# A routed block on one core: the second tile list worked in falling order, and the first tiles' copies, squares, alignments and sets reordered

## What was changed

The second list is worked in falling order: `owners`, row numbers, shares and flags are written reversed, so that the empty tiles come first and expert 0 comes last. Empty tile j takes rows of its own (`strays`), not tokens 0 to 127 each time. The flags stand on the last tile of each expert (now its first in order) and on some tiles behind it; empty tiles have none. ScalarE copies the inputs of tiles 0, 1 and 2 ahead of or between squares, tile 4's input ahead of the load of Exp's table, and runs all late squares in one row; it loads Sqrt's table ahead of them. TensorE inverts the first shares behind tile 1 and not behind tile 0, aligns tiles 24 to 31 behind tile 2 and not behind tile 3. VectorE takes the first shares inside `place_choices`, lays the sets in two halves, and does `ids` ahead of `own_tiles`; `invert` waits for each half on its own.

```diff
@@ -247,6 +247,7 @@
         padpos = sb("pad_places", [P, LAST])
+        strays = sb("empty_tile_rows", [P, JB])
         padhot = waves[:, 0:LAST * P // 2].bitcast(BF16).rearrange("p (e n) -> p e n", e=LAST)
...
@@ -454,7 +455,7 @@
 
-        CONSTS = 15
+        CONSTS = 16
         WARM = 10
...
@@ -464,8 +465,8 @@
         AR = len(RING)
-        SQUARED = [[], [16, 17], [18, 19], [20, 21, 22, 23], [24, 25, 26, 27, 28, 29, 30, 31]]
-        ALIGNED = [[], [22, 23], [], [24, 25, 26, 27, 28, 29, 30, 31]]
+        EARLY_SQUARES, MORE_SQUARES, LATE_SQUARES = range(TB, TB + 4), range(TB + 4, TB + 6), range(TB + 6, NT)
+        ALIGNED = [[], [22, 23], [24, 25, 26, 27, 28, 29, 30, 31]]
         LATE = (4, 5, 2, 3, 4, 5, 4, 5, 6, 4, 5, 6, 4, 5, 6, 4)
...
@@ -603,6 +604,8 @@
             nc.gpsimd.iota(whole[:, :], [[P, TB]], base=P - 1, channel_multiplier=0,
+                           allow_small_or_imprecise_dtypes=True).then_inc(s_const, 1)
+            nc.gpsimd.iota(strays[:, :], [[-P, JB]], base=P * (JB - 1), channel_multiplier=1,
                            allow_small_or_imprecise_dtypes=True).then_inc(s_const, 1)
...
@@ -1240,6 +1243,7 @@
                 ln[0] += 1
+                first_shares()
                 counts = more.rearrange("p (e m) -> p e m", e=E)
...
@@ -1266,7 +1270,7 @@
                 lnk(v.tensor_scalar(owner, owner, float(E - 1), None, ALU.min))
-                v.tensor_copy(owners[:, FA:NSEQ], owner[0:1, :]).then_inc(s_own, 1)
+                v.tensor_copy(owners[:, FA:NSEQ], owner[0:1, ::-1]).then_inc(s_own, 1)
 
...
@@ -1275,15 +1279,14 @@
                 lnk(v.tensor_scalar(crossing, crossing, float(4 * P), -float(GONE), ALU.is_ge, ALU.mult))
-                lnk(v.tensor_tensor(crossing, crossing, lastt[0:1, :], ALU.add))
+                lnk(v.scalar_tensor_tensor(crossing, crossing, -1.0, lastt[0:1, :], ALU.add, ALU.add))
                 along = spread(tiles[0:1, 0:1], [[1, JB], [0, E]])
                 lnk(v.tensor_reduce(marks, one, AX.X, ALU.max))
-                lnk(v.tensor_tensor(one, along, spread(tbeg[0:1, 0:1], [[0, JB], [1, E]]), ALU.is_equal))
+                lnk(v.tensor_tensor(one, along, spread(lastt[0:1, 0:1], [[0, JB], [1, E]]), ALU.is_equal))
                 lnk(v.tensor_reduce(owner[0:1, :], one, AX.X, ALU.max))
                 lnk(v.tensor_tensor(marks, marks, owner[0:1, :], ALU.max))
-                lnk(v.scalar_tensor_tensor(marks, tiles[0:1, :], tend[0:1, E - 1:E], marks, ALU.is_ge, ALU.max))
-                v.tensor_scalar(flags, marks, 16.0, None, ALU.mult).then_inc(s_mark, 1)
+                v.tensor_scalar(flags[:, ::-1], marks, 16.0, None, ALU.mult).then_inc(s_mark, 1)
 
...
@@ -1297,19 +1300,18 @@
 
-            def lay_members():
-
-                for g in (2, 3):
-                    v.wait_ge(s_out[g], 16)
-                    v.wait_ge(s_rows[g], 16 * (GT if g == GB - 1 else 1))
-                v.wait_ge(s_sq, TB)
-                lnk(v.tensor_tensor(sets[:, :, 0, :], spread(partf[:, 0, 0:1], [[1, KB], [0, JB]]),
-                                    spread(tiles[:, 0:1], [[0, KB], [1, JB]]), ALU.is_equal))
-
-            def lay_numbers():
-
-                v.tensor_tensor(sets[:, :, 1, :], sets[:, :, 0, :], spread(numbers[:, 0:1], [[1, KB], [0, JB]]),
-                                ALU.mult).then_inc(s_numl, 1)
+            def lay_sets(h):
+
+                if h == 0:
+                    for g in (2, 3):
+                        v.wait_ge(s_out[g], 16)
+                        v.wait_ge(s_rows[g], 16 * (GT if g == GB - 1 else 1))
+                    v.wait_ge(s_sq, TB)
+                n, i0 = KB // 2, h * KB // 2
+                lnk(v.tensor_tensor(sets[:, i0:i0 + n, 0, :], spread(partf[:, 0, i0:i0 + 1], [[1, n], [0, JB]]),
+                                    spread(tiles[:, 0:1], [[0, n], [1, JB]]), ALU.is_equal))
+                v.tensor_tensor(sets[:, i0:i0 + n, 1, :], sets[:, i0:i0 + n, 0, :],
+                                spread(numbers[:, i0:i0 + 1], [[1, n], [0, JB]]), ALU.mult).then_inc(s_numl, 1)
 
...
@@ -1327,23 +1329,22 @@
                                 spread(tiles[:, 0:1], [[0, E], [1, JB]]), ALU.is_equal)
-                lnk(v.tensor_scalar(padset[:, E, :], tiles[:, :], tend[:, E - 1:E], None, ALU.is_ge))
-                v.tensor_scalar(padset[:, :, :], padset[:, :, :], lane[:, 0:1], None, ALU.mult).then_inc(s_oneh, 1)
+                lnk(v.scalar_tensor_tensor(padset[:, E, :], tiles[:, :], tend[:, E - 1:E], strays[:, :], ALU.is_ge, ALU.mult))
+                v.tensor_scalar(padset[:, 0:E, :], padset[:, 0:E, :], lane[:, 0:1], None, ALU.mult).then_inc(s_oneh, 1)
 
                 codes_ = psum[:, 7, JB:2 * JB]
-                later = owner
-                v.wait_ge(s_own, 2)
+                later = slotf[:, 0:JB]
                 lnk(v.tensor_scalar(later, codes_, 0.0, float(B * T), ALU.is_lt, ALU.mult))
                 lnk(v.tensor_tensor(later, later, codes_, ALU.add))
-                ins = v.tensor_copy(rows_ids[:, FA:NSEQ], later)
+                ins = v.tensor_copy(rows_ids[:, FA:NSEQ], later[:, ::-1])
                 for h in range(2):
-                    ins = v.tensor_scalar(hids[:, h:h + 1], later[:, JB - 1:JB], 2.0, float(h), ALU.mult, ALU.add)
+                    ins = v.tensor_scalar(hids[:, h:h + 1], later[:, 0:1], 2.0, float(h), ALU.mult, ALU.add)
                 ins.then_inc(s_ids, 1)
-                lnk(v.tensor_copy(kinds, bass.AP(psum[:, 7, 0:1].tensor, psum[:, 7, 0:1].offset,
-                                                 [psum[:, 7, 0:1].ap[0], [2 * JB, K], [1, JB]])))
+                lastj = psum[:, 7, JB - 1:JB]
+                lnk(v.tensor_copy(kinds, bass.AP(lastj.tensor, lastj.offset, [lastj.ap[0], [2 * JB, K], [-1, JB]])))
 
...
@@ -1397,20 +1398,19 @@
                 add_context(t)
-            first_shares()
             place_choices()
             lay_lanes(0)
+            scales(1)
             lay_lanes(1)
-            scales(1)
-            lay_members()
             pairs_of(1)
-            lay_numbers()
+            lay_sets(0)
+            lay_sets(1)
             pads()
+            ids()
             own_tiles()
-            ids()
             mark_tiles()
...
@@ -1691,20 +1691,32 @@
             copy_in(0)
-            for n in range(NSEQ):
-                if n + 1 < NSEQ:
+            copy_in(1)
+            for t in EARLY_SQUARES:
+                squares(t)
+            copy_in(2)
+            nc.scalar.activation(gates[:, 0:1], eps[:, :], ACT.Sqrt)
+            for t in MORE_SQUARES:
+                squares(t)
+            copy_out(0)
+            copy_out(1)
+            copy_in(3)
+            copy_out(2)
+            for t in LATE_SQUARES:
+                squares(t)
+            root(1)
+            copy_in(4)
+            nc.scalar.activation(gates[:, 0:1], eps[:, :], ACT.Exp)
+            shares(1)
+            copy_out(3)
+            copy_in(5)
+            act.wait_ge(s_pair, 2)
+            act.dma_start(x1_d[T:2 * T, C:RW].rearrange("(t p) k -> p t k", p=P),
+                          pairs[:, TB:2 * TB, :]).then_inc(s_sto[1], 16)
+            for n in range(4, NSEQ):
+                if n > 4 and n + 1 < NSEQ:
                     copy_in(n + 1)
-                for t in SQUARED[n] if n < len(SQUARED) else []:
-                    squares(t)
-                if n == len(SQUARED) - 1:
-                    root(1)
                 copy_out(n)
-                if n == len(SQUARED) - 1:
-                    shares(1)
-                if n == len(SQUARED):
-                    act.wait_ge(s_pair, 2)
-                    act.dma_start(x1_d[T:2 * T, C:RW].rearrange("(t p) k -> p t k", p=P),
-                                  pairs[:, TB:2 * TB, :]).then_inc(s_sto[1], 16)
 
...
@@ -1965,6 +1977,8 @@
                     k = i // TB % K
+                    if i == KB // 2:
+                        pe.wait_ge(s_numl, 3)
                     both = sets[:, i, ::-1, :] if k else sets[:, i, :, :]
...
@@ -2044,11 +2058,12 @@
                     count()
+                if n == 1:
                     invert_first_shares()
                         align(t)
-                if n == 3:
+                if n == 2:
                     rank()
```

## The program it belongs to

```python
# x: (2, 2048, 512); ctx: (2, 154, 512); 8 experts of 512 x 512
x = x + tanh(g_xattn[0]) * align(ctx, layernorm(x))   # path of least cost between the rows of ctx and of x;
                                                      # each x row gets the sum of the ctx rows it meets
xf = layernorm(x).reshape(4096, 512)
w, sel = top_k(xf @ gate_w.T, 2)                      # two experts for each token
w = softmax(w)
out = sum over the two of w * (xf @ expert_w[sel].T)
x = x + tanh(g_ffn[0]) * out
```

## Baseline

| | before |
|---|---|
| time, median of 3 runs (lowest to highest) | 583.71 us (582.79 to 586.08) |
| profiled execution, time / span | 581.6 / 579.8 us |
| TensorE (PE) busy | 438.0 us, 76% |
| VectorE (DVE) busy | 447.6 us, 77% |
| ScalarE (ACT) busy | 244.0 us, 42% |
| GpSimd (POOL) busy | 225.5 us, 39% |

### One profiled run, no edit

One profiled execution on the slowest core, in us unless ns is written; L12 is line 12 of the kernel. 1 busy time (PEld: TensorE's weight loads), 2 busy tenths in 40 slices (PEclk: granted clock), 3 DMA queues, 4 the chain that ended last, 5 costly groups with the idle time before them and its releaser, 6 DMA issues. The chain is left out here.

```text
span 579.8 us, 8105 instructions
## 1 busy us (share of the span) xinstructions
PE 438.0 (76%) x1869; PEld 254.8 (44%) x1869; DVE 447.6 (77%) x1955; ACT 244.0 (42%) x468; POOL 225.5 (39%) x214
## 2 busy tenths in 40 slices
PE   7989745556442300596897899999999999999970
PEld 7989733334332300243443544444444444444440
DVE  6768889999998888589866959957886878686600
ACT  5538787774745600596257122222222222222220
POOL 5560222000000000002071777676886687767522
PEclk9999975667755565689799899999999999999995
DMA  8966244460009100565999977797997789779743
GB/s 285 346 197 203 84 99 118 122 181 9 1 8 375 54 1 1 210 230 184 326 269 281 250 172 143 136 162 137 163 168 128 133 170 161 137 130 163 103 56 36
DMA packets 61388, 88.88 MB, mean 153 GB/s; under 512 B 24934, under 2 KB 25190, under 8 KB 61182
## 3 DMA queue, kind: packets, MB, share of 16 engines
q0 software_dynamic: 16048, 37.31, 35.8%
q1 hardware_dynamic: 38701, 42.64, 22.5%
q10 hardware_dynamic: 6592, 8.42, 4.9%
HBM read 48.92 MB, written 39.43 MB: 152 GB/s over the span
## 5 line engine op out<-in xcount | busy, mean ns | idle before, releaser
L1359 DVE STREAM_TRANSPOSE tokens<-stage 32x256 f32<-32x256 f32 x320 | 139.4, 436 | 39.5 <-DMA stage<-x_rows,row_ids 35.4
L725 POOL DMA_INDIRECT stage<-x_rows,row_ids x71 | 69.9, 985 | 202.5 <-DVE row_ids L1203 177.5
L2031 PE MATMUL psum<-big,tokens 128*128 x312 | 140.3, 592 | 0.0
L2031 PE MATMUL psum<-big,work 128*128 x248 | 115.7, 611 | 4.3 <-ACT work L1676 4.3
L2031 PEld LDWEIGHTS psum<-big,tokens 128*128 128x128 f32 x312 | 57.8, 190 | 65.5 <-issue 65.5
L745 POOL DMA_INDIRECT out_dram<-prow,row_ids x34 | 61.2, 1801 | 36.7 <-SPq L573 14.8
L2031 PEld LDWEIGHTS psum<-big,work 128*128 128x128 f32 x248 | 47.8, 196 | 61.4 <-issue 61.4
L745 POOL DMA_INDIRECT out_dram<-tokens,row_ids x36 | 57.2, 1588 | 44.9 <-SPq L573 18.2
L1687 ACT ACTIVATE tokens<-psum,tile_shares 128x512 f32<-128x512 f32 x36 | 24.7, 686 | 98.8 <-PE psum L2031 44.2
L1687 ACT ACTIVATE prow<-psum,tile_shares 128x512 f32<-128x512 f32 x34 | 23.3, 687 | 86.2 <-PE psum L2031 64.6
L1805 PE MATMUL psum<-ident,stage 128*128 128x128 f32 x128 | 29.6, 422 | 34.9 <-ACT big L1572 20.1
(11 more groups left out here) (391 smaller groups left out, 698.9 us busy)
## 6 DMA issues: line engine op xcount, KB each, us to landing
tokens<-in_x_dram SPq DMA_DIRECT2D x16, 1024.0 KB, 11.9
stage<-in_L_ffn_expert_w_dram ACTq DMA_DIRECT2D x8, 1024.0 KB, 5.5
out_dram<-tokens SPq DMA_DIRECT2D x8, 1024.0 KB, 9.4
x_rows<-tokens SPq DMA_DIRECT2D x7, 1024.0 KB, 8.3
tokens<-dist_rows SPq DMA_DIRECT2D x52, 64.0 KB, 2.1
dist_rows<-work SPq DMA_DIRECT2D x16, 160.0 KB, 2.0
dist_rows<-prow SPq DMA_DIRECT2D x5, 256.0 KB, 10.2
stage<-x_rows,row_ids POOLq DMA_INDIRECT x71, 4.4
```

Of the source, the lines that this page charges most:

```text
L725: pool.indirect_dma_start(out=xin[:, home(n), :], out_offset=None, in_=x1_d[0:T, :] if n < FA else x1_d[:, :], in_offset=bass.IndirectOffs ...
L1359: ins = v.transpose(to[:, :, :, NB * g:NB * (g + 1)], got[:, :, :, a, :])
L2031: ins = nc.tensor.matmul(psum[:, UP + n % UP, :], tileT(n, c), expT[:, bass.ds(own, 1), c, :].rearrange("p o d -> p (o d)"), start=(c == 0 ...
```

## Forecast, written ahead of the run

TensorE was taken as full from about 336 to 562 us, so gains lay only before and after: 583.7 - 8.7 (end) - 6.0 (front) = 569.0 us, range 563.5 to 576.5 us.

## Timing with the edit

Run time went down by 2.6%.

| | before | after |
|---|---|---|
| time, median (lowest to highest) | 583.25 us (581.3 to 586.08), 4 runs | 568.34 us (567.52 to 569.5), 4 runs |
| ratio after / before | | 0.9742, 95% interval 0.9696 to 0.9788 |
| profiled execution, span | 579.8 us | 567.3 us |
| granted TensorE clock, mean | 0.861 | 0.869 |

The account below looks back on a forecast made before the run.

Parts of the forecast that it names:

- The end: After the last half tile's scaling: unflagged expert 0 tiles let the last add start about 563.1 us, ending 571.1, 8.7 us less.
- The middle: From about 336 to 562 us: TensorE is full with the tiles' multiplications, and a new order of 71 tiles changes nothing.
- The feared pile of adds at the experts' bounds: Full stretch: ScalarE and TensorE wait for output buffers at eight experts, 2 us each; in the 588.0 us case; slower 0.03.
- The front, what is removed: Around the first list's tiles: of 9.3 us lost, 4.32, 1.79 and most of 1.95 go; 6 us counted net.
- the two costs set against the gain: First list: `place_choices` waits for first shares behind tile 1, ending up to 1 us later; tile 2 waits for tile 0's scaling.
- the row numbers come earlier by as much, so the gathers do as well, and the full stretch moves as a whole: Start of the second list: the 6 us counted at the first tiles carries through its gathers to the whole full stretch.

## Looking back

### Why the prediction was right, and where a step of it missed

The time was forecast as 569.0 us, 14.7 us under the kernel before, in two parts: 8.7 us at the end of the kernel and 6.0 us around the first list's tiles. The kernel takes 568.34 us. Both parts are real, and they are the main cause: with the falling list alone the kernel took 575.8 us, with the new order around the first tiles alone 576.4 us, beside 583.0 for the kernel before, and with both 568.3. That the sum came within 0.7 us is partly luck, as the steps show.

**The end: right, 8.2 us where 8.7 was forecast.** The reason given was that the last adds belonged to empty, flagged tiles, each waiting for the landing of the one before, 5.7 us apart. The waits are as described, but only the last two of the three tiles were empty; the first was the last tile of expert 7, flagged too. From the last scaling to the end of the span it was 17.3 us, and it is 9.1 with an unflagged end. The last adds then start 1.9 us apart, as fast as GpSimd issues them, or when their tile is scaled (once 3.4 us). That the flags are the cause, and not the 128 rows that the empty tiles shared, was shown by flagging three tiles of real rows at the end of the changed kernel: 579.8 us, 11.5 us more, with the adds 5.75 to 6.57 us apart, where those of the empty tiles were 5.71 and 5.86. The Trainium skill (DMA: Bandwidth & Descriptors, Anatomy of one DMA) says that most of a small transfer's fixed time is the wait until the last byte is confirmed in the target memory; the traces fit this, as an add that waits for another starts 5.7 us behind it and one that does not 1.9, but they do not divide the 5.7.

**The middle: right.** The 71 tiles still keep TensorE full from the first second-list tiles on. The feared pile of adds at the experts' bounds did not reach it: the row of TensorE shows no idle time between 345 and 554 us.

**The front, what is removed: right in kind, too small in size.** The forecast was that the 4.32 us that TensorE waited for a copy behind eight squares, the 1.79 us that the tile behind took longer, and most of the 1.95 us for the sets would go. They did, and so did the 1.25 us ahead of the first shares. The inversion (the 64 matmuls that make the row numbers) ended 9.7 us sooner, and not 6. Of the two costs set against the gain one did not come: tile 2 shows no wait for tile 0's scaling. The other came in another form: `place_choices` ended at 294.4 us, 0.6 us sooner than before, but TensorE was there earlier still and waits 1.09 us, which it did not before:

```profile
294.72 0.59 PE L1929 MATMUL psum<-sm,prow 128*128 128x512 bf16 x2 [1.09 <-DVE outside_last_tile L1265]
```

From its first tile to the inversion's end TensorE's idle time fell from 7.9 us to 1.6, and what its slow tiles took over 3.60 us each from 4.3 to 1.0. Of the latter 1.5 us lie in the first tile (6.14 us, then 4.64), which the change does not touch and the forecast did not count; in the kernel before this slow tile only shortened the wait for VectorE behind it. With the old order of copies, squares and alignments put back alone the changed kernel took 577.4 us, 9.0 us more. The halved sets and the sooner row numbers, to which the forecast gave part of the 1.95 us, bring nothing that can be told without it (577.4 us with them, 575.8 without, intervals overlapping); what they add to it was not measured.

**The step that failed: "the row numbers come earlier by as much, so the gathers do as well, and the full stretch moves as a whole".** The first gather of the second list came among the four 1 MB stores of the second batch's tokens, which begin at 313.8 us (311.4 before). Before, these had landed when it started at 332.4 us (the DMA engines moved 357 GB/s from 324 to 326 us, and 80 to 146 from there to 332), and it was 3.4 us to its tile's transposition. Now it starts at 323.7 us with the DMA engines full, and it is 6.0 us. TensorE idles 4.28 us, and from 328 to 334 us the granted clock has a mean of 0.72, between its two levels of 1.2 and 2.4 GHz (0.5 and 1.0), so a tile that takes 3.60 us takes 5.29. Windows of the changed kernel (after the stretch the busy us of TensorE, its weight loads, VectorE, ScalarE and GpSimd; last the granted clock, the busy share of the DMA engines and GB/s):

```profile
322.00:328.00 6.00, 3.50 (x9) 1.24 (x7) 5.56 (x17) 1.27 (x2) 3.35 (x4) 1.00 1.06 340
328.00:334.00 6.00, 4.22 (x9) 2.02 (x10) 1.80 (x8) 0.59 (x1) 3.16 (x3) 0.72 1.06 381
```

Of 9.7 us, 6.1 are left at the transposition and 4.3 at the last scaling. That the stores do it was shown by starting them only behind the first three gathers: the gather then took 3.5 us, TensorE idled 1.8 us and the tile behind it took 3.60. (It gained nothing in all, 576.2 us, since the first add of the second list waits for those stores: GpSimd stood 11.9 us, with gathers behind it.) Storing the last 1 MB of rows sooner, so that the gather starts at once behind the row numbers and not 1.3 us later, changed nothing either: 569.3 us, the gather took 7.9 us. The Trainium skill (DMA: Bandwidth & Descriptors, Queues, rings and completion order) says that each DMA engine takes turns between the queues that it has work for, a packet at a time; these gathers, which slow from 3.4 us to between 5.9 and 7.9 but do not wait for the stores' end, agree.

The forecast thus met the time with two misses of opposite sign, 9.7 us for about 6 at the inversion and a new wait of 4.3 us with a slow tile behind it. The 14.9 us between the medians are also more than the 12.5 between the traces, as the traced execution of the kernel before was 1.7 us under its median and that of the changed kernel 0.7 over. By the medians the front is worth 6.6 us alone and 7.5 us on top of the falling list (575.8 to 568.3), by the two traces 4.3.

What stays open: how the front's medians come to be 2 to 3 us over the traced 4.3. The likely reason is the trace of the kernel before. In it TensorE's wait ahead of the first shares was 1.25 us and the tile behind it took 3.60. In the traces of the two other kernels with the old order (the falling list alone, and the old order put back into the changed kernel) the wait was 3.2 us, that tile took 5.9, and the front was 3 to 5 us longer, 62.9 and 64.8 us for 59.8. One trace of each kernel does not settle how often either happens.

### What to carry to other kernels

Put work that must keep an order where nobody waits for it: three ordered adds at the end of the chain cost 8.2 us here, while the two that wait near the list's new start left TensorE without idle time. When a chain ahead of a gather is shortened, look at what the DMA engines carry at the new time of the gather and what the next ordered step waits for; a transfer that is moved ahead may meet stores that had been over. Among engines that each work in program order, look for a small copy that stands behind a row of other work: here it stood behind eight squares, and TensorE waited 4.3 us for it.

### What the runs showed of the hardware

In the rows here, an indirect add that GpSimd begins while VectorE runs a large instruction with both inputs in SBUF is held until that instruction ends. VectorE and GpSimd, first of the kernel before, then of the changed kernel:

```profile
317.14 4.29 DVE L1306 TENSOR_TENSOR tokens<-slot_parts_f,tiles 128x3968 f16<-128x3968 bf16 x1
...
322.33 4.28 DVE L1311 TENSOR_TENSOR tokens<-tokens,aT 128x3968 f16<-128x3968 f16 x1
```

```profile
317.46 5.40 POOL L745 DMA_INDIRECT out_dram<-prow,row_ids  x1 [12.99 <-ACT prow L1687]
323.16 4.88 POOL L745 DMA_INDIRECT out_dram<-prow,row_ids  x1 [0.30 <-issue]
```

```profile
308.87 2.23 DVE L1311 TENSOR_TENSOR tokens<-slot_parts_f,tiles 128x1984 f16<-128x1984 bf16 x1
...
313.28 2.22 DVE L1311 TENSOR_TENSOR tokens<-slot_parts_f,tiles 128x1984 f16<-128x1984 bf16 x1
```

```profile
310.49 2.03 POOL L748 DMA_INDIRECT out_dram<-prow,row_ids  x1 [1.06 <-ACT prow L1687]
314.36 2.56 POOL L748 DMA_INDIRECT out_dram<-prow,row_ids  x1 [1.84 <-ACT prow L1687]
```

Each add ends 1.42 to 1.43 us after the end of the VectorE instruction that it began in: 317.14 + 4.29 = 321.43 and 317.46 + 5.40 = 322.86; 322.33 + 4.28 = 326.61 and 323.16 + 4.88 = 328.04; 308.87 + 2.23 = 311.10 and 310.49 + 2.03 = 312.52; 313.28 + 2.22 = 315.50 and 314.36 + 2.56 = 316.92. With no such instruction beside it an add takes 1.55 to 1.64 us. So the most that an add lost was 3.8 us before and 1.0 us with the halved sets. It cost no time in the kernel before, as the gather behind these adds waited another 2.32 us for the row numbers. The Trainium skill (SBUF — State Buffer, Who interferes with whom) says that a VectorE instruction with two SBUF inputs contends with GpSimd instructions that read SBUF, and infers from its probe that descriptor generation escapes it; the rows here agree with the first and not with the second for these adds.
